# A second norm that gets its tokens centred, and bias products moved between gate items

### What does this kernel compute?

```python
h = _L0_tok_ref(x, L0_tok_W, L0_tok_b)                 # feat @ W + b, 64 images x 64 tokens x 64
h = h + _L0_attn_ref(_layernorm(h), ...)               # scores = sigmoid(u + q + c) @ w0, causal; scores @ emb
h = h + _L0_ffn_ref(_layernorm(h), ...)                # router on the mean over an image's tokens
...                                                    # three more blocks of attention and experts

def _layernorm(x, axis=-1, eps=1e-05):
    m = jnp.mean(x, axis=axis, keepdims=True)
    v = jnp.var(x, axis=axis, keepdims=True)
    return (x - m) / jnp.sqrt(v + eps)
# block 2: h = gelu(einsum(xe, W1) + b1), xe = xn * ln_g + ln_b: ln_b @ W1 is a part of the bias
```

### What was edited?

The attended values are accumulated onto the token product with centred weights (TOKWC) instead of the plain ones, and the centred token bias (TOKBC) is added; the result is the centred token, written to H, and the steps "sum" and "centring" fall away. The waits that guarded the scaled tokens' place move to GpSimd, which scales quarters 0 to 2. The core's own tokens, kept from H, now lack their mean: 16 small matmuls work out the token means, VectorE masks and sums them and adds them to the own tokens once, before these are stored. The 32 bias products of block 2 leave the last attend thread and are issued in four parts behind gate items 34, 36, 38 and 40.

```diff
-        def ln_head(v, S, i, g, src, st, mid=None, n=TJ):
-            nc.vector.tensor_reduce(stat(st, 0, g, n), src, AX.X, ALU.add).then_inc(S["sum"], 1)
-            v.wait_ge(S["sum"], i + 1)
-            nc.vector.scalar_tensor_tensor(out=tiles(XC, g) if mid is None else mid, in0=over(stat(st, 0, g, n), n), scalar=-1.0 / D, in1=src, op0=ALU.mult,
-                                           op1=ALU.add).then_inc(S["centred"], 1)
...
+        def token_means_pe(pe):
+            for q in range(NQ):
+                for r in range(4):
+                    ins = nc.tensor.matmul(PS[32 * r:32 * r + 32, 0, 64 + 8 * q:72 + 8 * q], ZS[:, q, r, :, :].rearrange("p h i -> p (h i)"),
+                                           TOKSUM[:, 0:8], start=True, stop=True)
+            ins.then_inc(s_mean, 1)
+
+        def add_own_means(v):
+            masked = TABLE_MEANS[:, 0:32].rearrange("p (q s) -> p q s", q=NQ)
+            v.wait_ge(s_mean, 1)
+            nc.vector.scalar_tensor_tensor(out=masked, in0=PS[:, 0, 64:64 + 8 * NQ].rearrange("p (q s) -> p q s", q=NQ), scalar=TOKSUM[:, 8:9],
+                                           in1=w["own"][:, :].unsqueeze(2).broadcast_to([P, NQ, 8]), op0=ALU.add, op1=ALU.mult).then_inc(s_owned, 1)
+            v.wait_ge(s_owned, 1)
+            nc.vector.tensor_reduce(OWN_MEAN, TABLE_MEANS[:, 0:32].rearrange("p (q s) -> p s q", q=NQ), AX.X, ALU.add).then_inc(s_own_mean, 1)
+            v.wait_ge(s_own_mean, 1)
+            v.wait_ge(own_h, NQ)
+            nc.vector.scalar_tensor_tensor(out=OWN_H, in0=OWN_MEAN.unsqueeze(2).broadcast_to([P, 8, D]), scalar=1.0 / D, in1=OWN_H,
+                                           op0=ALU.mult, op1=ALU.add).then_inc(own_h, 1)
...
+        SETUP_AFTER = (34, 36, 38, 40)
...
@@ def attend_pe(pe, q)
+            if q == NQ - 1:
+                token_means_pe(pe)
             pe.wait_ge(s_ss, q + 1)
...
-                    if q == NQ - 1:
-                        setup_b1_pe(pe, 0)
...
-                    x = ring.claim(pe, ("at", 0, q), [(s_hin, q + 1)])
-                    tokens_pe(x, q, w["tokW"], False)
+                    x = ring.claim(pe, ("at", 0, q), [(ln1["centred"], q + 1)])
+                    tokens_pe(x, q, TOKWC.rearrange("p s e -> p (s e)"), False)
...
             if q == NQ - 1:
-                for part in range(1, 4):
-                    setup_b1_pe(pe, part)
                 setup_aw_pe(pe)
                 own_pe(pe, range(NQ - 1))
...
@@ def attend_act(s, q)
-            ln_square(s, ln1, q, q, SQUARES[:, :, 0:D] if holds_eps(ln1, q) else SQ1, XQ[q])
+            ln_square(s, ln1, q, q, SQUARES[:, :, 0:D] if holds_eps(ln1, q) else SQ1, HQ[q])
...
@@ def attend_dve(v, q)
             nc.vector.tensor_tensor(HQ[q], PS[:, bank_of(("at", 0, q)), :].rearrange("p (s e) -> p s e", s=8),
-                                    w["tokb"][:, :].unsqueeze(1).broadcast_to([P, 8, D]), ALU.add).then_inc(s_hin, 1)
-            v.wait_ge(s_hin, q + 1)
-            v.wait_ge(s_key[q], 16 * 8)
-            if q < NQ - 1:
-                v.wait_ge(s_xt0, min(q + 2, NQ))
-                v.wait_ge(s_xsum, 1 if q < 2 else 2)
-            ln_head(v, ln1, q, q, HQ[q], LNS, XQ[q], n=QJ)
+                                    TOKBC.unsqueeze(1).broadcast_to([P, 8, D]), ALU.add).then_inc(ln1["centred"], 1)
             yield 6
             ln_var(v, ln1, q, q, SQUARES if holds_eps(ln1, q) else SQ1, LNS, n=QJ)
             select_own(v, OWN_H, own_h, HQ[q], q)
             if q == NQ - 1:
+                add_own_means(v)
                 yield 8
-                ln_scale(v, ln1, q, q, XQ[q], LNS, XQ[q], n=QJ)
+                v.wait_ge(s_key[q], 16 * 8)
+                ln_scale(v, ln1, q, q, XQ[q], LNS, HQ[q], n=QJ)
                 setup_b1_dve(v)
...
@@ def attend_pool(p, q)
             if q < NQ - 1:
-                ln_scale_pool(p, ln1, q, XQ[q])
+                p.wait_ge(s_key[q], 16 * 8)
+                p.wait_ge(s_xt0, q + 2)
+                p.wait_ge(s_xsum, 1 if q < 2 else 2)
+                ln_scale_pool(p, ln1, q, XQ[q], HQ[q])
...
@@ def front_pe(pe)
                 if t - 1 in ITEM_AT:
-                    gate_pe(pe, ITEM_AT[t - 1])
+                    x = ITEM_AT[t - 1]
+                    gate_pe(pe, x)
+                    if x in SETUP_AFTER:
+                        setup_b1_pe(pe, SETUP_AFTER.index(x))
...
@@ def own_tokens()
-                sp.wait_ge(own_h, NQ)
+                sp.wait_ge(own_h, NQ + 1)
```

More of the change, by code:

```diff
@@ L133, in build @@
         AW = sb("AW", [P, 64])
+        TABLE_MEANS = sb("TABLE_MEANS", [P, 40])
+        OWN_MEAN = TABLE_MEANS[:, 32:40]
         BN = sb("BN", [P, OJ, 9])
@@ L444, in build, with ln_scale_pool @@
         POOL_SCALED = (2, 3)
-        def ln_scale_pool(p, S, q, centred):
+        def ln_scale_pool(p, S, q, dst, centred):
             p.wait_ge(S["rstd"], q + 1)
-            nc.gpsimd.tensor_tensor(centred, centred, over(stat(LNS, 3, q, QJ), QJ), ALU.mult).then_inc(S["out"], 1)
+            nc.gpsimd.tensor_tensor(dst, centred, over(stat(LNS, 3, q, QJ), QJ), ALU.mult).then_inc(S["out"], 1)
         def top2_first(v, signal, lg, t, r, m8, pp, nj, E, factor=None):
@@ L852, in build @@
         s_yt = sem("rows_transposed")
-        ln0, ln1 = ({x: sem(f"ln{n}_{x}") for x in ("sum", "centred", "squared", "var", "rstd", "out")} for n in (0, 1))
+        ln0, ln1 = ({x: sem(f"ln{n}_{x}") for x in ("centred", "squared", "var", "rstd", "out")} for n in (0, 1))
         s_key = [sem(f"keys_moved_{q}") for q in range(NQ)]
@@ L1040, in prep_pool @@
             if q in POOL_SCALED:
-                ln_scale_pool(p, ln0, q, XQ[q])
+                ln_scale_pool(p, ln0, q, XQ[q], XQ[q])
             if q == 1:
@@ L1171, in attend_pe @@
             ins.then_inc(ring.filled[b], 1)
-        s_att, s_hin = sem("attended"), sem("attended_added")
+        s_att = sem("attended")
+        s_mean, s_owned, s_own_mean = sem("token_means_projected"), sem("own_means_masked"), sem("own_means_summed")
         def attend_act(s, q):
```

### What did one profiled run look like?

One profiled execution on the slowest core, in us unless ns is written; L12 is line 12 of the kernel. 1 busy time (PEld: TensorE's weight loads), 2 busy tenths in 40 slices (PEclk: granted clock), 3 DMA queues, 4 the chain that ended last, 5 costly groups with the idle time before them and its releaser, 6 DMA issues.

```text
span 311.7 us, 7162 instructions; the slowest of 8 cores (304.3 to 311.7 us)
## 1 busy us (share of the span) xinstructions
PE 240.2 (77%) x2762; PEld 175.8 (56%) x2762; DVE 198.0 (64%) x601; ACT 166.9 (54%) x272; POOL 90.0 (29%) x98
## 2 busy tenths in 40 slices
PE   0374866969998967758897985788679899799793
PEld 0021333547667534333796783676359878687682
DVE  0020345749779999994726787796575744866775
ACT  1010121769877999989736654527245545446351
POOL 7000022258389842693020452010202000001010
PEclk9999999999999997977955897555558999999899
DMA  6999999920100483200313000000000000000000
GB/s 139 245 241 247 237 249 237 221 58 4 28 12 23 110 277 87 66 0 2 137 34 106 2 1 2 1 0 0 0 3 0 2 0 1 3 0 2 0 7 13
DMA packets 11537, 21.78 MB, mean 70 GB/s; under 512 B 7264, under 2 KB 8560, under 8 KB 10352
## 3 DMA queue, kind: packets, MB, share of 16 engines
q1 hardware_dynamic: 11216, 21.27, 27.5%
q10 hardware_dynamic: 288, 0.07, 0.1%
HBM read 19.88 MB, written 0.39 MB: 65 GB/s over the span
## 4 chain that ended last, share of the span: by engine, by line
PE 33%; DVE 26%; issue 7%; ACT 6%; POOL 4%; POOLq 0%; DVEq 0%; ACTq 0%
PE PS L1393 9%; DVE BIG L1070 5%; PE PS L1382 5%; DVE XT L1070 4%; PE PS L1126 3%; PE PS L497 2%; DVE HO L1436 2%; ACT XT L1105 2%; PE PS L1140 1%; ACT BIG L1411 1%; DVE XS L546 1%; PE PS L670 1%; DVE BIG L484 1%; PE PS L1169 1%; DVE BIG L466 1%
## 5 line engine op out<-in xcount | busy, mean ns | idle before, releaser
L1393 PE MATMUL PS<-p_w,BIG 128*128 128x128 f32 x352 | 62.0, 305 | 6.4 <-ACT BIG L1411 2.3
L1393 PEld LDWEIGHTS PS<-p_w,BIG 128*128 128x128 f32 x352 | 52.3, 212 | 10.9 <-ACT BIG L1411 8.0
L1411 ACT ACTIVATE BIG<-PS,p_b 128x256 f32<-128x256 f32 x88 | 40.2, 473 | 31.4 <-PE PS L1382 30.5
L1382 PE MATMUL PS<-XS,WSPLIT 128*128 128x256 f32 x176 | 43.6, 347 | 2.2 <-DVE XS L546 2.2
L1105 ACT ACTIVATE BIG<-BIG 128x1408 f32<-128x1408 f32 (+3 forms) x22 | 34.7, 1596 | 7.0 <-DVE BIG L1070 7.0
L1105 ACT ACTIVATE XT<-XT 128x1408 f32<-128x1408 f32 (+3 forms) x22 | 34.5, 1598 | 1.2 <-DVE XT L1070 1.1
L1382 PEld LDWEIGHTS PS<-XS,WSPLIT 128*128 128x128 f32 x176 | 29.7, 219 | 5.2 <-DVE XS L546 2.2
L1070 DVE TENSOR_TENSOR BIG<-p_w,PS 128x1024 f32<-128x1024 f32 (+4 forms) x32 | 32.2, 1046 | 0.4 <-PE PS L1126 0.4
L1070 DVE TENSOR_TENSOR XT<-p_w,PS 128x1024 f32<-128x1024 f32 (+4 forms) x29 | 30.0, 1075 | 2.2 <-PE PS L1126 2.2
L877 PE MATMUL PS<-IMAGES,p_rowmap 112*32 112x448 f32 x112 | 16.5, 718 | 17.5 <-DMA IMAGES<-in_x 17.5
L1070 POOL TENSOR_TENSOR XT<-p_w,WORK 128x640 f32<-128x640 f32 (+3 forms) x15 | 22.4, 1499 | 15.9 <-PE PS L1126 15.9
(11 more groups left out here) (255 smaller groups left out, 415.8 us busy)
## 6 DMA issues: line engine op xcount, KB each, us to landing
IMAGES<-in_x SPq DMA_DIRECT2D x7, 1568.0 KB, 22.3
p_w<-in_w SPq DMA_DIRECT2D x2, 1024.0 KB, 4.8
XT<-in_x SPq DMA_DIRECT2D x1, 1568.0 KB, 28.3
p_w<-in_w SPq DMA_DIRECT2D x2, 544.0 KB, 4.4
LNB<-XA SPq DMA_DIRECT2D x32, 32.0 KB, 6.1
p_w<-in_w SPq DMA_DIRECT2D x3, 256.0 KB, 3.9
p_w<-in_w SPq DMA_DIRECT2D x1, 512.0 KB, 3.7
p_w<-in_w SPq DMA_DIRECT2D x1, 288.0 KB, 4.0
```

Of the source, the lines that this page charges most:

```text
L1382: ins = nc.tensor.matmul(PS[:, ZBANKS[k % 3], 0:2 * GC], w1_part(n, low, c), XS[:, g, :], start=low == 0, stop=low == 1)
L1393: ins = nc.tensor.matmul(PS[:, YBANKS[Y_OF[k] % 2], block(j, P)], HB[:, k % 3, block(TI * (j % 2) + j // 2, P)], down_weights(n, c), start ...
L1411: nc.scalar.activation(HB[:, k % 3, :], PS[:, ZBANKS[k % 3], 0:2 * GC], GELU[n], bias=w[f"b1_{n}"][:, c:c + 1]).then_inc(s_hact, 1)
```

### What were the times without the change?

| what | us |
|---|---|
| median of 3 runs (lowest, highest) | 313.45 (312.21, 315.83) |
| profiled execution, span of its slowest core (core 1) | 311.7 |
| busy in the span: PE, DVE, ACT, POOL | 240.2, 198.0, 166.9, 90.0 |
| sum and centring on DVE, quarter 1, 2, 3 | 0.70 + 1.68, 0.70 + 0.84, 0.69 + 0.69 |
| bias products of the last quarter on PE, first part and rest | 1.05, 2.84 |
| busy in 90 to 102: DVE, ACT | 9.96, 9.79 |
| busy in 102 to 114: DVE, ACT | 12.00, 12.00 |
| busy in 126 to 138: PE, DVE, ACT | 6.56, 11.93, 10.76 |
| busy in 138 to 150: PE, DVE, ACT | 9.49, 6.31, 10.43 |

### Faster or slower?

The edit cost 1.1% of the run time.

The changed kernel takes 317.60 us (median of 4 runs, 315.29 to 318.92) against 313.38 us before (4 runs, 312.21 to 315.83). The ratio is 1.0114, with a 95% interval of 1.0068 to 1.0160: slower by 2 to 5 us. The profiled execution took 318.48 us; its slowest core is core 5 with a span of 316.7 us.

The account below looks back on a forecast made before the run. ScalarE was taken as full where it can be in the gate stage, and TensorE as ending last at the seam. The terms -1.6 - 1.5 - 1.0 + 0.5 = -3.6 us gave 309.8 us, range 306.8 to 312.9.

Parts of the forecast that it names:

- The seam: Behind the last gate item: without the bias products the scaled tokens decide, closing image sums start near 159.55, not 161.07: -1.6 us.
- the price of the moved products: Between the last four even gate items: about 3.8 us of TensorE, mostly in its waits for ScalarE: +0.5 us.
- The norm of quarter 2: Gate stage: its sum and centring (0.70 + 0.84) leave the chain over GpSimd to the image sums: -1.5 us.
- The norm of quarter 1: Gate stage: its sum and centring (0.70 + 1.68) leave the same chain, but a full ScalarE follows: -1.0 us.
- the own means: At the seam: about 1.3 us of VectorE, expected to fit beside GpSimd's power; the slower case has them delay scaling 1 us.
- a way to the other side: Whole kernel: products cost 3.8 us, own means 1 us, gate stage gives nothing, seam -1.6: about 316.7 us.
- That term: In the slower case: the bias products hold back the last scores by all of 3.8 us.

### Why was the prediction wrong?

The forecast was 309.8 us, faster by 1%; the kernel got slower by 1.1% (317.60 against 313.38 us). **The main cause is the bias products of block 2 between the last gate items.** With them put back into the last attend thread, and all else of the change kept, the kernel took 311.72 us, 1.0% less than the kernel before, which took 314.77 us beside it. Moved alone, in the kernel before, they made it 319.16 us, 1.6% more.

The stretches named here are these. Quarter 3 goes from the score mask of quarter 2 on VectorE to that of quarter 3, the last. In it stand the image sums of quarter 2, TensorE's products that sum its normed tokens over each image. The seam goes from the last mask to the first expert product. The values are means over the cores of a profiled execution.

- *The step that failed: the price of the moved products.* The prediction let most of their time fall into TensorE's waits for ScalarE and put the rest, behind the image sums, at +0.5 us. They cost 4.24 us in quarter 3 (33.65 us with them, 29.41 us with them put back). The size was wrong for two reasons that the rows before showed or could have shown, and for the clock:
  - *Where they stand.* Up to the image sums TensorE has waits. Behind them it was busy 9.15 of 10.59 us in the kernel before, and two of the four parts stand there; they take 2.1 us, or 3.7 us at half the clock. The stretch behind the sums grew from 10.6 to 13.5 us, with TensorE busy throughout. With the four parts all ahead of the sums, and the wait of the next point taken away, the quarter took 29.40 us and the kernel 312.88 us, 0.7% less than the kernel before (314.75 us beside it). Against 32.11 us with the wait taken away alone, the place is worth 2.71 us.
  - *What they wait for.* The first part waits for all the late parameters, of which the last landed at 133.7 us on the slowest core. In the last attend thread, at 150.7 us, this wait was over long ago; behind item 34 it held up TensorE's whole queue on six cores, by 1.0 to 1.8 us. The prediction did not look at it. With a semaphore of their own for the two tensors the quarter shrank by 1.54 us and the kernel took 315.46 us, against 314.77 us of the kernel before beside it.
  - *The clock.* The prediction priced the parts at the full clock (3.8 us in all; the rows give 1.05 + 2.84). Behind the image sums the granted clock was 0.52 to 0.66 of the full one (0.67 to 0.80 before), that is mostly at 1.2 GHz instead of 2.4, and the gate products around the parts went from 1.02 to 1.83 us as well. This spread the cores: 32.3 to 35.8 us for the quarter, and the slowest core makes the time. Length times clock is 7.9 to 8.1 us on every core there; by this estimate the same matmuls at the full clock would have fitted under ScalarE's own work of 8.6 to 10.2 us.
- *What moves the clock* is settled only in part. The products did not bring the lower level in: in the kernel before it came on all eight cores too, at most 2.5 us from the start of the image sums, and lasted about 6.8 us. On the slowest core TensorE had waited 2.08 us for ScalarE a little earlier. In the changed kernel it lasted 10.2 to 20.5 us, and with the products put back again about 6.8 us, 3.5 on one core. With the semaphore of their own it lasted 6.8 to 13.6 us, and with all four parts ahead of the sums 3.4 us on six cores, 10.2 and 13.6 us on two. That the products' single column causes it is not borne out: 48 columns instead left the mean of the stretch at 0.59 (0.60). Why it lasts longer with them, and not on every core, is open.
- The Trainium skill (TensorE: Matmul & The Clock Gate, "What's actually happening") says that the array's default state is the throttled one and that activity releases it. The trace has the two levels, but on the slowest core TensorE's record has no gap in 13.25 us (141.80 to 155.05) and the clock stayed at 0.50, so work without a gap did not release it there, and the measurement decides. (The ends of matmuls in such a record are modelled; how full the array was it does not show.)
- *The norm of quarter 2: forecast -1.5 us, measured -0.54 us* (quarter 3's stretch, 29.95 us before, 29.41 us with the products put back). The centring did leave VectorE, but ScalarE had the next sigmoid (1.78 us) ahead of the square in its program: on one core the tokens were centred at 126.13 us and the square began at 127.92. The kernel before had shown it: ScalarE waited only about 0.16 us for the centring, on every core. The Trainium skill (TensorE: Matmul & The Clock Gate, "Architectural detail") calls ScalarE's queue strictly first in, first out, and the trace agrees.
- *The norm of quarter 1: forecast -1.0 us, measured -0.72 us*, the same on every core. It is the norm's: the stretch took 29.2 us in every version with the new norm and 29.9 us with the products moved alone.
- *The seam: forecast -1.6 us* (its rows, 161.07 to 159.55, make 1.5), *measured -1.41 us* (19.10 to 17.69 us). Right in mechanism: the weight parts on ScalarE hold the square, the own products end ahead of the scaled tokens, and the own means fit inside GpSimd's power. That the own products end as much as 3.36 us ahead was not foreseen; they ran at the full clock, in 2.89 us instead of 4.71.

The prediction had a way to the other side, 316.7 us, with the products holding back the last scores by all of 3.8 us; slower by over 1% had a chance of 0.08. That term came, at 4.24 us. The rest of it did not: the own means delayed nothing, and the norm gave 1.26 us. That the total lies near is in part luck.

Summed over the changed stretches: -0.72 - 0.54 - 1.41 + 4.24 = +1.57 us. The kernel's +4.2 us (+2.1 to +5.0 by the interval) is more. A part is that the slowest core counts and not the mean: from core 1 before to core 5 after the same stretches make -0.72 + 5.21 - 1.46 = +3.03 us of the 5.0 us between their spans. On these two cores 3.08 us more stand in the loading phase ahead of quarter 1's mask (in the mean 1.78 us), and 1.07 us less behind the first expert product (in the mean 0.47 us more), where nothing was changed. It was not settled whether that is more than scatter. With the products put back the stretches do not add up to the kernel either: -1.5 us against -3.0 us (-1.8 to -4.3).

### What carries over to other kernels?

Before work is moved into an engine's gaps, the gaps have to be counted in the very stretch where it will stand, at the clock that the engine has there: TensorE was busy 73% of the whole quarter before, but 9.15 of 10.59 us in its last third, and there even at less than the full clock. Moved work takes its waits along: one semaphore that counts all loads is harmless late and a stall of the whole queue early. A step that is freed on one engine is worth only what the next engine's fixed order lets through; the wait that the next engine has for it, 0.16 us here, says so in advance.

### What was not expected of the hardware?

- TensorE stayed at the lower level of its clock for 13.25 us in which its record shows no gap, on the slowest core of the changed kernel. In the kernel with the semaphore of their own, two cores ran the same 150 matmuls without a gap in 14.73 us at a mean clock of 0.54 and in 11.56 us at 0.70: the clock was worth 3.2 us.
- How long the clock stayed low around the image sums changed with the place of 32 small products, while it fell with none of them there too: about 6.8 us with none between the gate items (3.5 on one core), 10.2 to 20.5 us in the changed kernel, 3.4 us on six of eight cores with all four parts ahead of the sums.
- A 64-row, 128-column weight load with its product took about the same time for 48 columns as for 1: eight instructions 1.09 against 1.05 us at the full clock, 1.94 against 1.86 us at half of it.
